# The expert router of a gated cross-attention block, cut into a part for six batches and a part for two

### Which function is being tuned?

```
x = x + tanh(g_xattn) * attention(ctx, layernorm(x))
n = layernorm(x)
P = softmax(n @ Wg)                       # 896 rows, 8 experts
topk = the two largest of P               # ties: the lower expert
Pn = P * mask / (sum(P * mask) + 1e-9)
y  = sum over e of Pn[:, e] * (gelu(n @ W1[e] + b1[e]) @ W2[e] + b2[e])
x = x + tanh(g_ffn) * y
```

### What does the change do?

The router becomes a class of its own with tensors that live through both blocks, and is called twice: for batches 0 to 5 (`EARLY`) within the last batch of attention, for batches 6 and 7 (`LATE`) in `experts`. The diff, cut to its core:

```
+class Router:
+    def largest(self, dve, values, onehot, r, c):      # 4 steps: ==max, *rank, max, ==
+    def pick_first(...):    # max, left = logits - max (-> left_done), largest
+    def pick_second(...):   # wait left_done; rest = left - BIG*first, max, largest, hit (-> hits_done)
+    def weigh(...):         # wait hits_done, rexp_done; 9 steps; the two gate columns (-> gated)
+    def place(...):         # wait slot_done; 4 steps; slots (-> slots_done)
+    def scatter(self, pool, rows_dram, rows1, rows2, b):   # two indirect DMAs
...
 POOL, attention:
+            def set_tables():    # 8 memsets rank, ones, base, wait, 8 memsets base, lower, 2 iotas
...
                 if s == 4:   ... blank ...
+                    set_tables()
...
+            def copy_rows(t, p):      # wait x2_done; rows2[:, row] = x2[:, row] on POOL
             def head(t, p, h, previous, following, after):
                 ...
                 late_rstd(t, p, h, previous)
+                late_copy(t, p, h, previous)          # h = 5, the batch before
+                if h == H - 1 and not following:
+                    ... waits: filled, row_copied, tables_set, gated >= 2, slots_done >= 1
+                    scatter_rows(0, B - 3)            # batches 0 to 4
             def close(t, p):
                 for h in range(H, END):
                     late_rstd(t, p, h, None)
+                    late_copy(t, p, h, None)
+                    if h == OUTPUT_AT[1]:
+                        scatter_rows(B - 3, B - 2)    # batch 5
 ACT, attention, last batch:
-                if not following and h < B - 1: high_turned(h)
+                h < 3: keep_turned(2h), keep_turned(2h + 1)   # copy of turned x2, two buffers
+                h == 4: wait left_done; eprob[EARLY] = exp(left[EARLY])
+                h == 6: keep_turned(B - 2)
 DVE, attention, last batch:
-                    if h < B - 1: low_turned(h)
+                h == 3: wait tables_set, logit_done >= 6; pick_first
+                h == 4: pick_second      h == 5: weigh      h == 6: place
 PE, attention, last batch:
-                    if h < B - 1: turn(t, p, h)
-                    if h: logits(h - 1)
+                1 <= h < 4: logits(2h - 2), logits(2h - 1)    # plain f32, 2 products
+                h < 3: turn(2h), turn(2h + 1)                 # two PSUM banks in turn
+                h == 5: place_early()     h == 6: turn(B - 2)
+            def place_early():
+                pe.wait_ge(router.hits_done, 1)
+                ... lower x hits, 5 products ones x hits[b], ones x base (-> slot_done)
 close:  turn(B - 1), logits(B - 2) (waits slots_done >= 1), logits(B - 1)
 experts, POOL:
-  rank, before, ones, lower, iotas; 16 scatters
+  base8, upto, b2x, upto select, 12 memsets; wait gated >= 4, slots_done >= 2; 4 scatters
 experts, ACT:
+  first of all: wait left_done >= 2, eprob[LATE] = exp
-  copy of rows1 to rows2
 experts, DVE:
-  the router over 8 batches; b1t copy within it
+  pick_first, pick_second, weigh, place on LATE (112 x 2 x 8); b1t copy; then the plan as before
 experts, PE (behind the transpose of b1rows):
-  wait before_done; ones x before (72 columns), lower x hit (64 columns)
+  ones x base, 6 products ones x hit[b] (24 columns each); wait hits_done >= 2;
+  2 products ones x hit, lower x hit[LATE] (-> slot_done); wait gated >= 4
```

More of the change, by code:

```diff
@@ L408, in late_rstd, with late_copy, scatter_rows @@
                     output_rstd(*batch)
+            def copy_rows(t, p):
+                row = bass.ds(2 * t + p, 1)
+                pool.wait_ge(x2_done.sem, x2_done.at(t, p, 1))
+                pool.tensor_copy(rows2[:, row, 0:D].rearrange("q a d -> q (a d)"),
+                                 x2[:, row, :].rearrange("q a d -> q (a d)")).then_inc(row_copied.sem, 1)
+            def late_copy(t, p, h, previous):
+                for n, batch in due(OUTPUT_AT[2:3], h, (t, p), previous):
+                    copy_rows(*batch)
+            def scatter_rows(first, last):
+                for b in range(first, last):
+                    router.scatter(pool, rows_dram, rows1, rows2, b)
             def head(t, p, h, previous, following, after):
@@ L1076, in sem @@
             return st.enter_context(nc.semaphore(name))
[L1078 to L1082, removed]
         pT = sb("pT", [E * B, M])
-        rows2 = sb("rows2", [M, B, ROW])
-        before = sb("before", [M, B + 1, E])
-        lower, ones = sb("lower", [M, M]), sb("ones", [M, M])
-        slots = sb("slots", [M, 2, B], I32)
         base8 = sb("base8", [1, E])
@@ L1141, in load_rows @@
                 if i == 0:
-                    sp.wait_ge(scattered, 16 * 2 * B)
+                    sp.wait_ge(router.scattered, 16 * 2 * B)
                 if i >= 3:
@@ L1214, in _ @@
-            pool.wait_ge(slots_done, 1)
-            for b in range(B):
-                for c, rows in enumerate((rows1, rows2)):
-                    pool.indirect_dma_start(out=rows_dram, out_offset=bass.IndirectOffsetOnAxis(
-                        ap=slots[:, c, b:b + 1], axis=0), in_=rows[:, b, :], in_offset=None) \
-                        .then_inc(scattered, 16)
+                pool.memset(turn6[:, i, :], float(i)).then_inc(ptables_set, 1)
+                pool.memset(at6[:, i:i + 1], float(T * (i + 1))).then_inc(ptables_set, 1)
@@ L1221, in add @@
+            pool.wait_ge(router.gated, 4)
+            pool.wait_ge(router.slots_done, 2)
+            for b in range(B - 2, B):
+                router.scatter(pool, rows_dram, rows1, rows2, b)
             def add(i):
@@ L1237, in _ @@
         def _(act):
+            act.wait_ge(router.left_done, 2)
+            act.activation(router.eprob[:, LATE], router.left[:, LATE], ACT.Exp).then_inc(router.rexp_done, 1)
             act.copy(w2h[0][:, GRP:], w2s[:, GRP:]).then_inc(w2h_done, 1)
-            act.wait_ge(router_step, 2)
-            act.activation(prob[:], left[:], ACT.Exp).then_inc(rexp_done, 1)
-            act.copy(rows2[:, :, 0:D], rows1[:, :, 0:D]).then_inc(copied, 1)
             act.wait_ge(b1t_done, 1)
@@ L1325, in _ @@
+            router.pick_first(dve, logit[:], LATE, 1)
+            router.pick_second(dve, LATE, 1)
+            router.weigh(dve, rows1, rows2, gates, LATE, 1)
+            router.place(dve, pm[1][0:M, 0:2 * E].rearrange("q (b e) -> q b e", e=E), LATE, 1)
             dve.wait_ge(btr_done, 1)
             dve.tensor_copy(b1t[:], pm[0][:, 0:E * FB]).then_inc(b1t_done, 1)
-            dve.wait_ge(rexp_done, 1)
-            step(dve.tensor_reduce(red[:, 1], prob[:], AX, ALU.add))
-            step(dve.reciprocal(red[:, 2], red[:, 1]))
@@ L1341, in _ @@
-            largest(prob[:], first[:], 3)
-            step(dve.scalar_tensor_tensor(left[:], first[:], -BIG, prob[:], ALU.mult, ALU.add))
-            largest(left[:], second[:], 5)
-            step(dve.tensor_tensor(hit[:], first[:], second[:], ALU.add))
-            for b in range(B):
-                step(dve.tensor_tensor(before[:, b + 1, :], before[:, b, :], hit[:, b, :], ALU.add))
-            before_done_here = dve.tensor_tensor(key[:], prob[:], hit[:], ALU.mult)
-            before_done_here.then_inc(before_done, 1)
@@ L1356, in _ @@
-            dve.wait_ge(pnorm_done, 1)
-            dve.tensor_scalar(rows1[:, :, D], red[:, 4], gates[0:M, 1:2], None, ALU.mult).then_inc(gated, 1)
-            dve.tensor_scalar(rows2[:, :, D], red[:, 6], gates[0:M, 1:2], None, ALU.mult).then_inc(gated, 1)
-            dve.wait_ge(slot_done, 1)
-            slot = pm[1][0:M, 0:B * E].rearrange("q (b e) -> q b e", b=B)
-            step(dve.tensor_tensor(key[:], slot, first[:], ALU.mult))
-            step(dve.tensor_tensor(left[:], slot, second[:], ALU.mult))
```

290 lines of the change are left out of this document (184 added, 106 removed).

### What did one profiled run look like?

The page is one execution under the profiler, slowest core; times in us unless marked ns, Lnnn a source line. Parts: engine busy times, 40 slices in busy tenths (PEclk is TensorE's granted clock), DMA queues, the critical chain, the costliest instruction groups (busy, mean ns, idle before and its releaser), DMA issues. The chain is left out here.

```text
span 534.3 us, 9451 instructions
## 1 busy us (share of the span) xinstructions
PE 443.3 (83%) x3229; PEld 369.2 (69%) x3229; DVE 288.4 (54%) x698; ACT 296.9 (56%) x652; POOL 191.4 (36%) x208
## 2 busy tenths in 40 slices
PE   2673799999989999998988824259999999999990
PEld 1453476767767676776766621059999999999990
DVE  2684324263443525344346346128888888888850
ACT  3434467666666666667566320037676766776630
POOL 4420163553716345281631034701332222233322
PEclk9976799999999999999999865559999999999996
DMA  7400010000000019994000005285777777784323
GB/s 192 107 29 0 1 30 0 30 3 2 30 0 29 0 39 289 241 253 176 1 1 2 0 11 198 88 276 176 207 200 206 202 207 215 244 255 91 45 29 88
DMA packets 41864, 56.04 MB, mean 105 GB/s; under 512 B 1745, under 2 KB 37153, under 8 KB 41808
## 3 DMA queue, kind: packets, MB, share of 16 engines
q1 hardware_dynamic: 36864, 49.80, 31.1%
q0 software_dynamic: 4960, 5.72, 7.0%
HBM read 40.37 MB, written 16.07 MB: 106 GB/s over the span
## 5 line engine op out<-in xcount | busy, mean ns | idle before, releaser
L1229 POOL DMA_INDIRECT acc_scratch<-yv,xt x28 | 49.1, 1754 | 130.8 <-DVE yv L1430 126.5
L1252 ACT ACTIVATE hf<-ph,b1t 128x256 f32<-128x256 f32 x112 | 47.1, 472 | 49.1 <-PE ph L1497 48.3
L728 DVE TENSOR_REDUCE negmax<-sc 112x1 f32<-112x487 f32 x64 | 42.1, 659 | 44.9 <-PE sc L959 44.9
L553 ACT ACTIVATE prob<-sc,negmax 112x487 f32<-112x487 f32 x64 | 43.6, 681 | 12.5 <-DVE negmax L728 9.4
L984 PEld LDWEIGHTS po<-probt,vals 125*64 125x64 f32 (+1 forms) x512 | 24.8, 137 | 22.7 <-issue 15.4
L561 ACT COPY probt<-pt 125x448 f32<-125x448 f32 x64 | 34.7, 542 | 9.8 <-PE pt L967 9.8
L959 PE MATMUL sc<-keys,queries 64*112 64x488 f32 x128 | 35.3, 629 | 5.6 <-ACT keys L502 3.4
L1412 DVE TENSOR_TENSOR hl<-hf,hh 128x512 fp32r<-128x512 f32 x56 | 38.8, 693 | 1.9
L967 PEld LDWEIGHTS pt<-ident,prob 112*125 112x125 f32 x256 | 36.0, 188 | 4.1
L967 PE MATMUL pt<-ident,prob 112*125 112x112 f32 x256 | 37.9, 272 | 0.0
L1410 DVE CAST hh<-hf 128x512 fp32r<-128x512 f32 x56 | 24.2, 432 | 24.5 <-ACT hf L1252 23.9
(11 more groups left out here) (264 smaller groups left out, 1351.3 us busy)
## 6 DMA issues: line engine op xcount, KB each, us to landing
w_next<-in_L_ffn_W SPq DMA_DIRECT2D x10, 1024.0 KB
rows_scratch<-blank SPq DMA_DIRECT2D x2, 4257.0 KB, 33.2
w_third<-in_L_ffn_W SPq DMA_DIRECT2D x8, 1024.0 KB, 7.7
w1s<-in_L_ffn_W SPq DMA_DIRECT2D x5, 1024.0 KB
w2s<-in_L_ffn_W SPq DMA_DIRECT2D x5, 1024.0 KB, 9.4
xt<-rows_scratch SPq DMA_DIRECT2D x14, 258.0 KB, 2.8
ctx_t<-in_ctx SPq DMA_DIRECT2D x8, 375.0 KB
w1s<-in_L_xattn_Wkv SPq DMA_DIRECT2D x1, 1024.0 KB, 12.9
```

The costliest lines, as they stand in the source:

```text
L553: act.activation(prob[:, h % 2, 0:JA], sc[h % 2][0:M, 0:JA], ACT.Exp, bias=negmax[:, h % 2:h % 2 + 1], accum_out=total[:, p, h:h + 1]).the ...
L728: dve.tensor_reduce(negmax[:, h % 2:h % 2 + 1], sc[h % 2][0:M, 0:JA], AX, ALU.max, negate=True).then_inc(max_done.sem, 1)
L1229: pool.indirect_dma_start(out=acc_dram, out_offset=bass.IndirectOffsetOnAxis(ap=xt[i % 3][:, n, D + 1:D + 2].bitcast(I32), axis=0), in_=yv ...
L1252: last = act.activation(hf[:, n % 3, u], ph[n % 3][:, u * T:(u + 1) * T], ACT.Gelu, bias=b1t[:, col])
```

### How long did it take before?

| | |
|---|---|
| median of 3 runs | 540.36 us (537.32 to 542.07) |
| the profiled execution | 536.03 us, of which the span is 534.3 us |
| PE busy | 443.3 us (83%), granted clock 0.921 on average |
| DVE, ACT, POOL busy | 288.4 us (54%), 296.9 us (56%), 191.4 us (36%) |

### What was predicted before the run?

It took POOL's scatters, one every 1.25 us, to set the start of a PE-full expert stage. Terms -4.2 - 14.1 + 5.8 + 1.25 = -11.3 us from 540.36 gave 529.1 us, range 523 to 535.5.

### Faster or slower?

The edit saved 3.0% of the run time.

The changed kernel takes 524.52 us (median of 4 runs, 523.40 to 524.93) against 541.22 (4 runs, 537.32 to 543.33): ratio 0.9696, 95% interval 0.9637 to 0.9755. The same kernel, launched again with the experiments, took 526.59 (6 runs) against 538.11 (11 runs), ratio 0.9777 (0.9737 to 0.9817). The profiled execution is 523.4 long with a span of 521.7, 12.6 under the span of before.

A forecast was written before the change was run, and what follows sets the result against it.

The forecast's parts named there:

- rival A: Attention's last batch: early slots come soon enough that early scatters cost nothing, only 1.25 is lost; 522.6 us; chance 0.12.
- Late part, -4.2: Late router behind attention: slots stand 7.45 us into the block instead of 11.67, despite an added wait for PE's sums.
- Slots to first tile, -14.1: From late slots to PE's first tile turn: 12.0 us instead of 26.1, bound by b2's chain, 1.8 behind the tile.
- Early part, +5.8: Last batch of attention: ten scatters ahead of batch 7's power on POOL make attention end later, a loss of 5.8 us.
- The attention path, 2 to 5 us, hidden: PE waits for the second pick in head 5, delaying attention 2 to 5 us, hidden behind POOL's late power.
- Tables, +1.25: POOL's tables move to the start-up, ahead of a job PE waits for: 1.25 us charged, 0 to 1.7 possible.
- B: Scatters beside DVE work are slow: all ten stretched give 535.4 us, only DVE's 3.39 us counting gives 532.5; chance 0.13.
- C: Slower than before: twelve early and four late scatters all stretch, from 0.8 us each; 546.5 us at 1.2; chance 0.03.
- D: PE and DVE wait for each other in heads 5 to 7, nothing is scattered within attention; 532.6 us; chance 0.07.

The follow-up runs named there:

- Sum on DVE: Changed kernel with the six early batches' hits and base summed on DVE, so PE needs one product for them instead of seven; 524.51 us.
- combined kernels: Changed kernel with later tables and place, DVE sum, earlier w2 split, early scatters split six, two, four: 520.48 us; the same with ScalarE writing b2x's zeros: 519.93 us.
- Batch 5 behind: Changed kernel with batch 5's two scatters moved from behind the power in attention to the experts block, ahead of the four late ones; 524.40 us.
- four behind: Changed kernel with eight early scatters ahead of the power, none behind it in attention, and four in the experts block ahead of the late ones; 522.73 us.
- place later: Changed kernel with PE's sums for the early slots moved from head 5 to head 6, behind the products with the values; 527.45 us.
- the combined kernel with the zeros on ACT and the early row load: Combined kernel with ScalarE writing b2x's zeros and SP issuing the first two tiles' row loads ahead of expert 2's weights; 516.73 us.
- all behind: Changed kernel with all twelve early scatters moved to the experts block ahead of the four late ones, the early choice staying in attention; 529.53 us.

### Why was the prediction right, and where its terms were off?

Sign, mechanism and range held: b2's chain took the place of the scatters, as forecast. That the range held is in part luck: 524.52 lies 1.5 above its lower end, in the part that it kept for rival A, and A's mechanism didn't come. Step by step:

- **Late part, -4.2.** From the block's first step to the end of the slots it took 327.87 - 320.33 = 7.54, forecast 7.45; the added wait for PE's sums was 1.70, forecast 1.5. "Sum on DVE" shows that it hung on PE's seven products: with six of them gone, the wait is gone. b1's transfer stands ahead of them in the same chain (320.29, 2.29 long); no run took it away.
- **Slots to first tile, -14.1.** From the end of the slots to the first turn 339.79 - 327.87 = 11.92, forecast 12.0. Its reserve was mis-sized: 0.8 us of slack instead of 1.8, because I gave all scatters one length and the third took 2.07. That the reserve also covers expert 2's weights held for the changed kernel (2.79 from the last scatter's start to the rows' load, priced at 2.85), but not for "sum on DVE" (4.20) and the combined kernels (4.28, 5.12).
- **Early part, +5.8.** The block starts 6.4 later on the common ruler (16.58, 22.95). That this is so near is luck, two errors that nearly cancel. Slots stood at 301.25, not 302.5: the first pick found its place already at 290.59, and the second started behind the w2 split, which began at 294.04, a microsecond earlier than in the earlier trace rows. So POOL's list in attention ended at 318.10, on the common ruler 1.6 ahead of the forecast's 319.4. On the other side the barrier holds the block 2.2 us behind that end, which I had at nothing: I ended attention with the engines' last instructions. "Batch 5 behind" and "four behind" show that the scatters behind the power cause it.
- **The attention path, 2 to 5 us, hidden.** 2.9 us by "place later", hidden as forecast. The power came 2.07 behind the variance's end (314.56 - 312.49), not "some 6", since the variance was late itself.
- **Tables, +1.25.** 1.2 at PE's first product behind them, 0.6 to 1.2 at the first scores.
- **The expert stage** runs 1.03 shorter from the first turn on, which no term had. The other runs have 180.30 to 182.05 there; the cause wasn't tried and stays open.

**The number.** The sum of -11.3 stands against -12.6 of the two profiles. Of the 4.6 us between 529.1 and the median, 1.3 is that; the rest is the offset. I carried the 4.3 us between the profiled execution of before and its median over to the changed kernel, whose median lay 1.1 above its profile at first. Its second launch came to 526.59. So the one-launch median flattered the change by about 2 us; the medians of before differ too, and the gain is 16.7 us in the first launch and 11.5 in the second.

**Rivals.** B and C are excluded for these sizes: nine of the ten scatters took 0.94 to 0.96 beside attention's last DVE work, and the first 1.11 as in the earlier trace rows; in "four behind" four ran beside the late router's steps of 112x16 and took 0.94 to 1.00. What stretched a scatter was the large split of two SBUF operands. The Trainium skill (SBUF — State Buffer, "SBUF: two separate sides") describes the shared port pair as an exclusive lock that such an operation holds for its whole length. The rows agree (1.13 of delay for 1.21 of split; 0.23 where 0.36 of the split was left), and rival B had charged it to all of DVE's work. They don't settle who has to be first: the scatter begun 0.04 ahead of the split was held, the one begun 0.37 ahead of it wasn't. A failed: slots at 301.25 were too late for a power at 309.2. Its own sum was also off: with the early part at nothing it is -4.2 - 14.1 + 1.25 = -17.05, 523.3, since that part had 5.8 in the sum and not 6.5. D failed: ten scatters lay within attention.

### What carries over to other kernels?

Moving work out of a chain pays until the next chain: here b2's chain ended 0.8 us behind the rows' landing, so an edit gave up to 4.2 us alone, and those of the combined kernel with the zeros on ACT and the early row load 6.9. Making part of a choice early pays even where its scatters stay behind: 6.96 of the 11.86. The barrier between the blocks waited some 2 us for scatters just ahead of it, and not for the same scatters just behind it. A load issued ahead of a small transfer on the critical path can hold that transfer back: turning the two round gave 1.65. Compare profiles from an event behind the start-up, since a median of one launch can carry 2 us that no edit asked for.

### What did the hardware show that I had not expected?

- The block's first step on DVE waited 2.3 to 2.4 us at the barrier in every run where POOL had issued scatters behind the power, 3.41 to 3.58 behind the start of the last one, and 0.31 where it had not (batch 5, four or all behind).
- A scatter of 112 rows that began within a DVE split of 128x1024 with two SBUF operands, or up to 0.08 ahead of it, ended 0.81 to 0.82 behind the split in all thirteen profiles; one begun 0.37 to 0.81 ahead of it took 0.94 to 0.96.
- From the last scatter's start to the load that waits for it, it took 2.66 us with 2 MB of weights issued behind that load, and 5.1 with the same weights issued ahead of it and under way.
